# Constants before tokens, GpSimd relieved, projections between scan tiles, late scans among expert tiles

## The diff under test

- The projection weights and two small constants are loaded first; GpSimd issues only the first quarter of the first chunk's tokens until these have landed. The column sums of the weights take one matmul over weights reduced on VectorE, the fold is one instruction, and the first quarters are projected ahead of the remaining setup.
- GpSimd makes no squares: VectorE makes those of chunks one and two, ScalarE those of three and four. The sigmoid's guard, a minimum and an addition on GpSimd or VectorE, becomes a Relu with a bias ahead of Exp on ScalarE, and the 1 is added as the bias of Ln.
- Projection, sum and square sum become separate pieces (`ip_part`); those of the third chunk stand one behind each scan tile of the second, those of the fourth between `out_half` calls.
- The small projections of chunks three and four and both their scans now stand between quarters of the first pass's expert tiles; four product buffers instead of two for the last scan.
- The four first token tiles run in a new order, squares in halves, with one PSUM slot instead of two for `out_half`. Buffers move so that this fits.

```diff
 # SyncE
-        for dst, src in [(inpT_f32, inpT_h), (lnw_sb, lnw_h), (lnb_sb, lnb_h), (ones128, ones128_h),
-                         (ones96bf, ones96bf_h), (cconsts_sb, cconsts_h), (flags_sb, flags_h), (convw_sb, convw_h),
-                         (convb_sb, convb_h), (dtb_sb, dtb_h), (D_sb, Dcol_h), (Acols_sb, Acols_h)]:
+        for dst, src in [(inpT_f32, inpT_h), (lnw_sb, lnw_h), (ones128, ones128_h)]:
+            e.dma_start(out=dst, in_=src).then_inc(k_in, 16)
+        for dst, src in [(lnb_sb, lnb_h), (ones96bf, ones96bf_h), (cconsts_sb, cconsts_h), (flags_sb, flags_h),
+                         (convw_sb, convw_h), (convb_sb, convb_h), (dtb_sb, dtb_h), (D_sb, Dcol_h),
+                         (Acols_sb, Acols_h)]:
             e.dma_start(out=dst, in_=src).then_inc(k_const, 16)
...
 # GpSimd
-        load_x(0)
+        e.dma_start(out=xq(0, 0), in_=xTc_h[0, :, 0:2048]).then_inc(d_x[0][0], 16)
+        e.wait_ge(k_in, 48)
+        load_x(0, 1)
...
-        square(1, 0)
+        load_gu(0)
         e.wait_ge(p_sx, 4)
         e.wait_ge(v_sq, 4)
         load_x(2)
-        square(1, 1)
-        square(1, 2)
-        square(2, 0)
+        load_gu(1)
+        load_gu(2)
...
         for j in range(NJ):
             c_mul(1, j)
-            if j == 6:
-                den(2)
-        dus(2)
-        den(3)
-        dus(3)
...
-            silu_den(k)
...
 # VectorE
-        e.wait_ge(k_const, 16 * NCONST)
+        e.wait_ge(k_in, 48)
         e.tensor_mul(Ws_f32..., inpT_f32..., lnw_sb...).then_inc(v_ws, 1)
+        e.wait_ge(v_ws, 1)
+        e.reduce_sum(Wsum[:], Ws_f32.rearrange("p (k m) -> p m k", m=96), axis=mybir.AxisListType.X).then_inc(v_wr, 1)
+        square(0, 0)
+        e.wait_ge(p_cs, 1)
+        e.scalar_tensor_tensor(inpTbf.rearrange("p (k m) -> p k m", m=96),
+                               pb[4][:, 0:96].unsqueeze(1).to_broadcast([128, 16, 96]), -INV_D,
+                               Ws_f32.rearrange("p (k m) -> p k m", m=96), ALU.mult, ALU.add).then_inc(v_wc, 1)
...
         conv(0)
-        den(0)
+        square(1, 0)
+        square(1, 1)
         u_fin(0)
+        square(1, 2)
+        square(1, 3)
         dus(0)
...
         for j in range(NJ):
             scan(1, j)
-            if j == 2:
-                var(2)
-            elif j == 4:
-                xp(2)
-            elif j == 5:
-                conv(2)
-            elif j == 8:
-                u_fin(2)
+        var(2)
         y_out(1)
+        xp(2)
         m_half(0, 0)
         m_half(0, 1)
...
+        for i in range(3):
+            v3(i)
+            m_half(i + 1, 0)
+            x2(i)
+            m_half(i + 1, 1)
+            if i:
+                z_of(i - 1)
+            v4(i)
         v3(3)
         x2(3)
-        v4(2)
         z_of(2)
+        var(3)
         v4(3)
+        conv(2)
         z_of(3)
+        xp(3)
+        u_fin(2)
+        conv(3)
+        dus(2)
+        h_out(0, 0, 0)
         scan(2, 0)
...
 # TensorE
         for j in range(NJ):
             scan_in(1, j)
             if j >= 2:
                 y_sum(1, j - 2)
...
+            ip_part(2, j)
+        y_sum(1, 10)
+        y_sum(1, 11)
+        out_half(0, 0)
+        for i in range(6):
+            out_half((i + 1) // 2, (i + 1) % 2)
+            ip_part(3, 2 * i)
+            ip_part(3, 2 * i + 1)
+        turn(0)
...
         for k in range(8):
             gu_open(0, k, 0)
-            gu_mm(0, k, 0, 0, 0, 10)
-            overlap(3 * k + 1)
-            gu_mm(0, k, 0, 0, 10, KC)
-            gu_mm(0, k, 0, 1, 0, 5)
-            overlap(3 * k + 2)
-            gu_mm(0, k, 0, 1, 5, KC)
-            overlap(3 * k + 3)
-        y_sum(3, 11)
+            for i in range(8):
+                gu_mm(0, k, 0, i // 4, 4 * (i % 4), 4 * (i % 4) + 4)
+                between(k, i)
...
 # ScalarE, the sigmoid of an expert tile
-            e.activation(ex_buf(G)[:], slot[q_of(n)][:, 0:512], AF.Exp, scale=-1.0).then_inc(a_fe, 1)
+            e.activation(ex_buf(G)[:], slot[q_of(n)][:, 0:512], AF.Relu, bias=GUARD).then_inc(a_fe, 1)
+            e.wait_ge(a_fe, 2 * G + 1)
+            e.activation(ex_buf(G)[:], ex_buf(G)[:], AF.Exp, scale=-1.0, bias=GUARD).then_inc(a_fe, 1)
...
-            e.activation(ex_buf(G)[:], ex_buf(G)[:], AF.Ln).then_inc(a_fl, 1)
+            e.activation(ex_buf(G)[:], ex_buf(G)[:], AF.Ln, bias=1.0).then_inc(a_fl, 1)
```

More of the change, by code:

```diff
@@ L170, in build_program @@
     x2eB = [at(f"s_x2eB{i}", (128, 2048), F32, Q0 + 8 * K * i) for i in range(4)]
[L173 to L176, removed]
+    putw = region(Q0 + 32 * K, Q0 + 48 * K)
+    xp_b = [putw(f"s_xp{i}", (96, 514), F32) for i in range(2)]
+    V_b = putw("s_V", (96, 513), F32)
     R_b = putw("s_R", (96, 512), F32)
@@ L362, in build_program, with xsq_of, sq_bank, pr_of @@
     N0R = base(2)
+    SQ_ACT = [(2, 0), (2, 1), (3, 0), (2, 2), (3, 1), (2, 3), (3, 2), (3, 3)]
     def sq_done(e, c, q):
[L365 to L372, removed]
+        if c < 2:
+            e.wait_ge(v_sq, 4 * c + q + 1)
         else:
-            e.wait_ge(a_sq, 2 + q)
+            e.wait_ge(a_sq, SQ_ACT.index((c, q)) + 1)
     def xq(c, q):
         return xcb[c % 2][:, 2048 * q:2048 * q + 2048]
-    NCONST = 12
+    def xsq_of(c, q):
+        return xsq3[q] if c == 3 else xsq[q % 2]
+    def sq_bank(c):
+        return pb[4] if c == 3 else pb[2]
+    def pr_of(m):
+        return pr_b[m % 2] if m < 12 else prC[m % 4]
+    NCONST = 9
     def ex_buf(G):
@@ L395, in ipx, with ip_s @@
             m.then_inc(p_ip, 1)
+        def ip_s(c, q):
+            if q == 0 and c:
+                e.wait_ge(a_t1, c)
             for k in range(4 * q, 4 * q + 4):
@@ L484, in out_half @@
                 e.wait_ge(v_dbu, 48)
-            if g == 0 and i >= 2:
-                e.wait_ge(v_mr, i - 1)
-            elif g == 1:
+            else:
                 e.wait_ge(v_mr, i)
@@ L552, in dn @@
             m.then_inc(p_un, 1)
[L554 to L558, removed]
+        e.wait_ge(v_wr, 1)
+        e.matmul(pb[4][:, 0:96], ones128[:], Wsum[:], start=True, stop=True).then_inc(p_cs, 1)
         e.wait_ge(k_const, 16 * NCONST)
@@ L564, in pe_program @@
         m.then_inc(p_c0, 1)
[L565 to L569, removed]
+        for i in range(9):
+            ip_part(0, i)
         e.wait_ge(v_xhsq, 1)
-        e.wait_ge(v_wc, 1)
         for k in range(KC):
@@ L579, in pe_program @@
         m.then_inc(p_h, 1)
[L581 to L585, removed]
+        for i in range(9, 12):
+            ip_part(0, i)
+        for i in range(6):
+            ip_part(1, i)
         e.wait_ge(v_c, 1)
@@ L590, in pe_program @@
         sel_b(0)
-        ipx(1, 1)
-        ips(1, 1)
-        e.wait_ge(v_wc, 1)
+        for i in range(6, 9):
+            ip_part(1, i)
         e.wait_ge(v_h, 2)
@@ new lines, in pe_program, with between @@
+        turn(0)
+        out_half(3, 1)
+        turn(1)
+        turn(2)
+        r1(1)
+        turn(3)
+        def between(k, i):
+            if k == 0 and i == 3:
+                xproj(2)
+            elif k == 0 and i == 6:
+                dtproj(2)
+            elif k == 1 and i == 0:
+                sel_b(2)
+            elif k == 1 and (i == 5 or i == 7):
+                scan_in(2, (i - 5) // 2)
+            elif 2 <= k <= 4 and (i == 2 or i == 5 or i == 7):
+                scan_in(2, 3 * k - 4 + (0 if i == 2 else i // 2 - 1 if i == 5 else 2))
+            elif k == 3 and i == 0:
+                xproj(3)
+            elif k == 3 and i == 3:
+                dtproj(3)
+            elif k == 3 and i == 6:
+                sel_b(3)
+            elif k == 4 and i == 4:
+                sel_c(3)
+            elif k == 5 and i == 0:
+                scan_in(2, 11)
+            elif k == 5 and i >= 3 and i % 2:
+                scan_y((i - 3) // 2)
+            elif k == 6 and i % 2:
+                scan_y(3 + i // 2)
+            elif k == 7 and (i % 2 == 0 or i == 7):
+                scan_y(7 + (i + 1) // 2)
@@ L659, in pe_program, with scan_y @@
+        def scan_y(j):
+            scan_in(3, j)
+            if j >= 3:
+                y_sum(3, j - 3)
         for k in range(8):
             gu_open(0, k, 0)
-            gu_mm(0, k, 0, 0, 0, 10)
-            overlap(3 * k + 1)
-            gu_mm(0, k, 0, 0, 10, KC)
-            gu_mm(0, k, 0, 1, 0, 5)
-            overlap(3 * k + 2)
-            gu_mm(0, k, 0, 1, 5, KC)
-            overlap(3 * k + 3)
-        y_sum(3, 11)
[L669 to L673, removed]
-                    turn(4)
@@ L675, in pe_program @@
-        gu(1, 0, 0)
+            for i in range(8):
+                gu_mm(0, k, 0, i // 4, 4 * (i % 4), 4 * (i % 4) + 4)
+                between(k, i)
+        y_sum(3, 9)
+        y_sum(3, 10)
+        for v in range(8):
+            dn(0, v // 4, v % 4)
+            if v == 0:
+                y_sum(3, 11)
+            else:
+                out_half(4 + (v - 1) // 2, (v - 1) % 2)
+        turn(4)
+        gu_open(1, 0, 0)
```

(279 more changed lines are left out.)

455 lines of the change are left out of this document (200 added, 255 removed).

## What the kernel has to compute

```
x = x + layernorm(mamba(layernorm(x)))     # x: 4 x 2048 tokens x 2048
x = x + layernorm(ffn(layernorm(x)))

mamba(f): u = silu(conv3(layernorm(f) @ Win.T))          # 2048 -> 96 channels
          dt, B, C = split(u @ Wx.T);  delta = softplus(dt @ Wdt.T + b) * 0.001
          s_t = exp(delta_t * A) * s_(t-1) + delta_t * B_t * u_t    # 96 channels x 16 states
          y_t = sum_n(s_t * C_t) + u_t * D;   return y @ Wout.T + f
ffn(z):   shared = (silu(z @ Wg.T) * (z @ Wu.T)) @ Wd.T   # 8192 hidden columns
          routed = the same with 1024 columns, weighted per token by the top-2 softmax
          return shared + routed
```

## Where the time went without the edit

| what | value |
|---|---|
| median of three runs | 1858.73 us (1858.47 to 2035.85) |
| profiled execution, its own time | 1859.42 us |
| its span, slowest core | 1857.6 us (cores 1837.5 to 1857.6) |
| busy: TensorE, VectorE, ScalarE, GpSimd | 1663.9, 524.4, 272.6, 159.0 us |
| TensorE busy, 520 to 1750 us | 1224.0 of 1230 us, granted clock 1.00 |
| TensorE busy, 180 to 240 us | 20.8 of 60 us, granted clock 0.50 to 0.70 |
| chain that ended last, by engine | PE 80%, DVE 7%, issue 4%, DMA 4%, ACT 3%, POOL 1% |
| seven squares on GpSimd (L1435) | 3728 ns each |
| eight sigmoid guards on GpSimd (L1463) | 2003 ns each |
| VectorE waits for GpSimd's product with C before a scan, up to 520 us | 7.8 us |
| load of a token tile for the second half, on the chain at 366.76 us | 19.09 us |

### Its profile

One profiled execution on the slowest core, in us unless ns is written; L12 is line 12 of the kernel. 1 busy time (PEld: TensorE's weight loads), 2 busy tenths in 40 slices (PEclk: granted clock), 3 DMA queues, 4 the chain that ended last, 5 costly groups with the idle time before them and its releaser, 6 DMA issues.

```text
span 1857.6 us, 19583 instructions; the slowest of 8 cores (1837.5 to 1857.6 us)
## 1 busy us (share of the span) xinstructions
PE 1663.9 (90%) x7537; PEld 762.3 (41%) x7678; DVE 524.4 (28%) x698; ACT 272.6 (15%) x419; POOL 159.0 (9%) x179
## 2 busy tenths in 40 slices
PE   2758287879999999999999999999999999999984
PEld 2323132334444444444444444444444444444431
DVE  1486665551032113112211311121131113112224
ACT  0234542242001000000000000000000000000314
POOL 2243223201000000000000000000000000000000
PEclk9668588889999999999999999999999999999997
DMA  8346277383433442542543354344434433643673
GB/s 139 46 65 147 107 149 123 58 215 69 86 73 69 71 88 46 96 85 46 102 79 69 68 91 71 66 90 74 86 68 79 81 68 73 131 71 66 106 214 156
DMA packets 24042, 171.33 MB, mean 92 GB/s; under 512 B 4432, under 2 KB 4560, under 8 KB 7056
## 3 DMA queue, kind: packets, MB, share of 16 engines
q0 software_dynamic: 17632, 135.01, 40.8%
q1 hardware_dynamic: 6320, 35.05, 5.4%
HBM read 288.28 MB, written 16.78 MB: 164 GB/s over the span
## 4 chain that ended last, share of the span: by engine, by line
PE 80%; DVE 7%; issue 4%; DMA 4%; ACT 3%; POOL 1%; SPq 0%; DVEq 0%; ACTq 0%; POOLq 0%
PE big L527 50%; PE big L548 25%; DVE s_xs L1108 2%; DMA s_Acols<-Acols 1%; DMA out<-s_x2eA 1%; DVE s_dBu L1099 1%; DMA s_xtB<-xtok 1%; PE big L393 1%; PE big L469 1%; PE big L397 1%; PE big L406 1%; ACT s_z4T L828 1%; ACT s_junk L1024 0%; ACT s_x2eB L982 0%; DMA s_x2eA<-x_stash 0%
## 5 line engine op out<-in xcount | busy, mean ns | idle before, releaser
L527 PE MATMUL big<-s_z4T,s_gubuf 128*128 128x512 bf16 x4514 | 1005.9, 382 | 12.8 <-ACT s_z4T L828 4.8
L527 PEld LDWEIGHTS big<-s_z4T,s_gubuf 128*128 128x128 bf16 x4608 | 453.4, 98 | 564.2 <-issue 30.2
L548 PE MATMUL big<-s_wdbuf,s_h 128*128 128x512 bf16 x2257 | 502.6, 382 | 10.9 <-DVE s_h L1195 8.3
L548 PEld LDWEIGHTS big<-s_wdbuf,s_h 128*128 128x128 bf16 x2304 | 226.7, 98 | 284.8 <-issue 17.0
L1195 DVE TENSOR_TENSOR s_h<-big,s_gs 128x512 bf16<-128x512 f32 x136 | 94.0, 692 | 818.3 <-PE big L527 796.0
L994 ACT ACTIVATE s_gs<-big 128x512 bf16<-128x512 f32 x133 | 79.3, 597 | 1193.8 <-PE big L527 1193.7
L1222 DVE TENSOR_TENSOR s_facc<-big,s_facc 128x1024 f32<-128x1024 f32 x96 | 117.6, 1225 | 217.6 <-PE big L548 217.6
L1427 POOL DMA_DIRECT2D s_gubuf<-Wgu x80 | 42.9, 537 | 890.9 <-PE big L527 890.9
L1108 DVE TENSOR_TENSOR_SCAN s_xs<-s_dA,s_state,s_dBu 128x512 f32<-128x512 f32 x36 | 51.7, 1437 | 19.2 <-POOL s_pr L1459 7.8
L1430 POOL DMA_DIRECT2D s_wdbuf<-Wdn x20 | 10.7, 536 | 492.9 <-PE big L548 483.1
L789 ACT ACTIVATE s_dA<-big,s_A 128x512 f32<-128x512 f32 x48 | 32.8, 684 | 85.8 <-PE big L454 76.0
(11 more groups left out here) (183 smaller groups left out, 582.2 us busy)
## 6 DMA issues: line engine op xcount, KB each, us to landing
s_gubuf<-Wgu POOLq DMA_DIRECT2D x80, 1024.0 KB, 8.0
s_wdbuf<-Wdn POOLq DMA_DIRECT2D x20, 2048.0 KB, 13.8
s_xcb<-xTc POOLq DMA_DIRECT2D x16, 512.0 KB, 14.2
x_stash<-s_mrA SPq DMA_DIRECT2D x6, 1024.0 KB, 4.1
s_xtA<-xtok SPq DMA_DIRECT2D x4, 1024.0 KB, 11.5
s_xtB<-xtok SPq DMA_DIRECT2D x4, 1024.0 KB, 15.3
s_x2eA<-x_stash SPq DMA_DIRECT2D x4, 1024.0 KB, 7.1
out<-s_x2eA SPq DMA_DIRECT2D x4, 1024.0 KB, 7.7
```

The source lines that it names most:

```text
L527: m = e.matmul(slot[q_of(n)][:, 512 * up:512 * up + 512], gubuf[L % NGR][:, 2048 * up + 128 * kk:2048 * up + 128 * kk + 128], z4T[g][:, 51 ...
L548: m = e.matmul(slot[q_of(n)][:, 512 * b:512 * b + 512], h_sb[g][:, 512 * k + 128 * (tt % 4):512 * k + 128 * (tt % 4) + 128], wdbuf[G % 2][ ...
```

## Measured

Change in run time: -4.5%.

The changed kernel takes 1776.08 us (median of four) against 1860.05 us: a ratio of 0.9547, 95% interval 0.9525 to 0.9569, faster by 4.5% and within the range. Each of the two medians includes one slow execution (1914.0 us, one die at a lower granted clock than the other, and 2035.85 us); without it they are 1775.08 and 1858.73 us, and all ratios here leave such executions out. The profiled execution of the changed kernel took 1775.08 us, its span 1773.5 us.

What follows compares the result with a forecast made beforehand. Before about 428 us TensorE was taken to wait in turn for constants, VectorE's scans and the token-tile chain, and to run dense behind. Gains of 21 + 28 + 19 + 18 = 86 us, 81 kept, gave 1778 us, range 1752 to 1810.

Steps and rivals of the forecast that it cites:

- Gains before 428 us reach the end in full: Whole kernel: TensorE runs dense behind about 428 us, so time gained ahead of that shortens the total in full.
- Start: Up to the first projection: weights there near 15 us, projections start near 27 instead of 49.6, 21 us gained.
- The stretch up to the first scan tile: First projection to first scan tile, 38.6 us before: no GpSimd squares, guard off the path, 6 us gained.
- The first two scans: First scan tile to output projection, 96.3 us before: scans shorter without GpSimd's squares, 11 us gained for each of two.
- Token tiles: Output projection to first expert tile, 60.6 us before: four tiles take 40 to 42 us, 19 us gained.
- First expert pass: 105.4 us before: VectorE's scan tiles and expert outputs give about 87 us, TensorE needs about 76; 18 us gained.
- Down projections: Behind the first expert pass: they keep the wait for a token tile, nothing gained.
- The 5 us taken off the sum: Whole kernel: 81 us kept of 86, since ScalarE takes over squares and guards and fixed order adds waits.
- The sum of 86: Whole kernel: gains of 21, 28, 19 and 18 us added up, before the total was lowered to 81.
- Half clock through the first eight expert tiles: Feared slower case: matmuls there take 450 ns, not 216; 60 us lost, kernel 1898 us; chance of slower 0.02.

## Looking back

### Why the prediction was right

The kernel became 84 us shorter, from 1860.05 to 1776.08 us; 1778 had been forecast. Three costs explain about half of it, each shown by a run of its own: constants that land beside tokens (12.6 us more when the tokens are no longer held back), GpSimd's squares beside VectorE's scans (11.8 us more with six squares back on GpSimd; 8.8 us of longer scans in the trace of the kernel before), and the sigmoid guard that GpSimd ran in the first expert pass (18.9 us less when it alone leaves the kernel before). They come from different kernels, so they need not add up exactly, but their stretches in the traces do not overlap. The other half is a shorter setup (14 us), the second scan and the token tiles, and is shown only in part. That the total came out within 2 us is partly luck: the stretches missed their forecasts by up to 6 us in both directions.

- **"Gains before 428 us reach the end in full."** Right within 2 us: the dense part began 86.1 us earlier and the span fell by 84.1. The 2.0 us more in the dense part are not explained; they compare different cores, and the cores of one execution span 13 us.
- **Start, 21 us forecast, 27.2 measured.** The mechanism was right, the size was off. The weights were expected near 15 us and the projections near 27; the matmul on the constants ran at 17.4 and the first projection at 22.4. The missed term was the rest of the setup: a run that lets all tokens go at once still gains 14 us at this point, because the column sums take one matmul and small matmuls have moved behind the first projections.
- **The stretch up to the first scan tile, 6 us forecast, 1.9 measured.** The reason, squares and guard, is seen in the trace of the kernel before: on the path, beside squares on GpSimd, a VectorE product of 96x1 took 3.26 us (0.16 after) and the guard on VectorE 2.76. But the small matmuls that left the start stand in this stretch now (2.2 us), and the first small projection runs 2.75 us after its input is ready, behind pieces of the second chunk's projection. Start and this stretch together were forecast at 27 and gave 29.1.
- **The first two scans, 22 us forecast, 24.9 measured: right number, half the reason.** The forecast took 11 us from each scan, for GpSimd's squares and the guard. That squares stop scans is shown: one scan of 1.2 us took 7.95 us beside two squares; the stretch grew from 71.4 to 79.7 us with four idle products that nothing waits for, and to 83.3 with six squares back on GpSimd, four of them in this stretch. In the kernel before that was the first chunk's scan alone: from its first selection to the second chunk's first product took 50.5 us and takes 37.3, and of these 13.2 us 8.8 are shorter scans. The second scan's 11.7 us owe nothing to squares, since the last had ended 7 us before it. There the trace shows 4.2 us of VectorE's instructions for the third chunk's convolution and sigmoid that have left, and one wait of 4.51 us for ScalarE, which had itself waited 3.67 us for a guard of 2.7 us on GpSimd; no run tests these. The Trainium skill, "SBUF — State Buffer", section "SBUF: two separate sides", says that VectorE and GpSimd share a pair of SBUF ports as an exclusive lock, which also a VectorE operation with two SBUF inputs takes against a GpSimd operation that reads SBUF. The trace agrees: the scan reads both inputs from SBUF and stood still, while the product that reads PSUM kept its 0.68 us beside a GpSimd product.
- **Token tiles, 19 us forecast, 16.5 measured.** The forecast of 40 to 42 us was 2 to 4 us short of the 44.2 measured: VectorE was busy 31.9 us and ScalarE 30.3, where four tiles of 7 us had been counted, and the rest are waits, most of them between the two. Moving the chunks' chains out is part of the gain: with the third chunk's convolution, sigmoid and small projections put among the token tiles this stage takes 6.7 us more, and the kernel 3.2. Halving the squares gives 2.8 us of the stage. The remaining 7 us are open. In the kernel before it was mainly the fourth chunk's chain that stood there: TensorE waited 15.3 us at its projection and 9.6 us at its C selection, ahead of output projections and transposes in program order. No run moved that chain.
- **First expert pass, 18 us forecast, 19.5 measured: right number, for another reason.** The forecast let VectorE's scan tiles and expert outputs set the pass, 87 us, against 76 for TensorE, and credited the new order. It took 85.8 us, but TensorE was busy 82.5 of them, VectorE 65.3, and TensorE's only waits inside the pass were 3.1 us at its end, for GpSimd's last two products. TensorE also carries small projections there that the 76 left out, and ran its first 16 matmuls at 357 ns. So the two limits lie close together, and that 87 came out is luck in part.

```profile
174.66:260.44 85.78, 82.45 (x333) 33.48 (x334) 65.30 (x94) 47.55 (x81) 22.23 (x24) 0.96 0.71 135
```

(Busy us in that stretch of the changed kernel: TensorE, weight loads, VectorE, ScalarE, GpSimd; then clock, DMA share, GB/s.) What had made the pass long was missed: the kernel before, with only the guard of the expert tiles taken off GpSimd (the 1 is added by ScalarE's Ln, the minimum is left out), runs it in 84.5 us instead of 105.2. The guard of 2.1 us, on an engine that was 6 to 8 of 20 us busy, cost 20 us, because the product with C stood behind it: in each of the last four expert tiles TensorE waited 2.7 to 2.9 us for that product, and its next eleven matmuls took 275 to 424 ns each instead of 231 (granted clock 0.55 behind the second of these waits, from 310.07 to 314.60 us). So the late scans' new place and the four product buffers did not shorten the pass; the new order lets the chains leave the token-tile stage.

- **Down projections, nothing forecast, 3.7 us lost.** The wait for a token tile was expected to stay as it was. The tile is there 38.0 us after the first down projection and was there after 35.8: its load is issued 24.1 us after it (at 284.55 us) and not 16.5, though it then takes 13.7 us and not 19.1. That is 2.3 of the 3.7 us; the rest is lost behind it, where TensorE waits for transposed tiles. VectorE's wait, before and after:

```profile
386.01 1.28 DVE L1137 SCALAR_TENSOR_TENSOR s_mrB<-s_xtB,s_cols,big 128x1024 f32<-128x1024 f32 x1 [6.29 <-DMA s_xtB<-xtok]
...
298.45 1.28 DVE L1201 SCALAR_TENSOR_TENSOR s_mrB<-s_xtB,s_cols,big 128x1024 f32<-128x1024 f32 x1 [9.97 <-DMA s_xtB<-xtok]
```

- **The 5 us taken off the sum.** The sum of 86 was the better number for the span's 84.1. Of the waits that were feared 2.5 us came in the token tiles and 3.7 in the down projections, but start and scans gave more than forecast. Half clock through the first eight expert tiles, the way to a slower kernel, stayed away: the clock was 1.00 from 180 to 240 us.

### What to carry to other kernels

Look at a lightly used engine by what stands behind its instructions, not by its busy share: 2 us of GpSimd per expert tile cost 20 us of a pass, and a scan beside 7.2 us of squares took 6.7 us longer. Let small constants that everything waits for land before large transfers are issued; 6 KB took 5 us with most of the tokens held back and 21 to 23 us beside them. When a reschedule moves several things at once, undo them one at a time: here the late scans' move looked like the gain of the first expert pass and was not.

### What the runs showed of the hardware

A record counts the time in which VectorE is held by GpSimd as busy: the scan beside two squares is one instruction of 7.95 us, so the stall shows in the mean of the group (1959 against 1224 ns) and in no list of waits.

A held instruction need not get its turn between two GpSimd instructions. With the two squares back to back (65.41 to 72.62 us) the scan that came at 65.76 ended only at 73.71; with four products in a row (64.43 to 81.52), each of which waits for a semaphore of the one before, scans ended while products were still to come (64.91 to 69.18, 70.85 to 73.65). What decides between the two is not shown. GpSimd loses too when it alternates with VectorE: the first of these four products took 3.66 us, the other three 4.33 to 4.34.

The order of issue alone did not protect the small constants. In all three kernels they go out on SyncE's queue and the tokens on GpSimd's, and with the tokens issued at once the last of the twelve constants landed near 30.5 us, against 31.5 in the kernel before and near 14 us (issued at 8.59, 5.1 to landing) with the tokens held back. The Trainium skill, "DMA: Bandwidth & Descriptors", section "Issuing engines are not separate DMA queues", says that transfers from different engines run on the same 16 DMA engines and interleave. The landing times agree.
